# Loading the experts' biases last and choosing the last tiles inside the last turn

## The edit

The biases are loaded after all other constants by 6 transfers into free rows of other buffers (`w_2`, `xt`, `gT`, `trial`, `cmp`, `hb`), and rounded by 7 pairs of operations in turn 0: on ScalarE ahead of `gate_tanh.0`, on VectorE ahead of `gate_mul.2`. Row 0 of `w_2` is loaded after that. The 17 picks for the flush are made in turn `LAST` in the places that its table has for picks, ahead of which the list's lengths are copied to `tail`; the eight fills wait for `tail` alone, and the fetches for the scatters. The flush takes 27 tiles instead of 28, while its buffers and dummy rows keep 28 places. The tables that order the steps stay as they were.

```diff
-FLUSH_TILES = 28
+FLUSH_TILES = 27
+FLUSH_SLOTS = 28
...
-    if name == "pick" and at[0] >= PICKS_ALL and p == LAST:
-        return False
...
-                sp.wait_ge(s_wiped, 1)
-                for k, first in enumerate(BIASES):
-                    sp.dma_start(bias_f[0:1, first:first + I], a["b_13"][0:I, k // 4, k % 4:k % 4 + 1].rearrange("i o -> o i"),
-                                 allow_slow_non_contiguous=True).then_inc(s_bias, 16)
                 const(s_attn_const, gn[:, GN_IN, :], a["gn_wb"])
...
+                by_row = a["b_13"].rearrange("i c j -> (c j) i")
+                for row, k, n in bias_at:
+                    sp.dma_start(row[:, 0:n * I].rearrange("o (k i) -> o k i", i=I),
+                                 by_row[k:k + n, 0:I].rearrange("(o k) i -> o k i", o=1),
+                                 allow_slow_non_contiguous=True).then_inc(s_bias, 16)
...
             def before_experts():
-                sp.wait_ge(s_fill, 16 * FLUSH_TILES)
+                sp.wait_ge(s_set, SET_BIAS)
+                const(s_ffn_const, w_2[0:1, :].rearrange("i (e d) -> i e d", d=D), w_2_rows[0:1])
+                sp.wait_ge(s_fill, 16 * FLUSH_SLOTS)
...
             def fill(p, e):
-                sp.wait_ge(s_scat, scattered(PAIRS - 1))
                 sp.wait_ge(s_tail, 1)
...
                     if turn_is(p, FLUSH):
+                        sp.wait_ge(s_scat, scattered(PAIRS - 1))
                         sp.wait_ge(s_filler, 16 * E)
...
             def before_attention():
-                act.wait_ge(s_bias, 16 * len(BIASES))
-                act.wait_ge(s_set, SET_ZERO)
-                nc.scalar.activation(wZ[0:1, :], bias_f[0:1, :], ACT.Copy).then_inc(s_bhi, 1)
                 for i in range(ATTN_PIECES + FFN_STAGES, 2 * len(PIECES)):
                     split_piece(i)
...
+            def round_biases():
+                act.wait_ge(s_bias, 16 * len(bias_at))
+                act.wait_ge(s_set, SET_ZERO)
+                for row, first in bias_parts:
+                    nc.scalar.activation(wZ[0:1, first:first + row.shape[1]], row, ACT.Copy).then_inc(s_bhi, 1)
+
             def gate_tanh(p, c):
+                if turn_is(p, 0) and c == 0:
+                    round_biases()
...
             def before_flush():
-                nc.vector.tensor_copy(tail[:, :], heads[:, RUN, 0:E]).then_inc(s_tail, 1)
-                for k in range(PICKS_ALL, LAST_PICK + 1):
-                    choose_tiles(LAST, FLUSH, k).then_inc(s_top, 1)
+                pass
...
+            def biases_low():
+                dve.wait_ge(s_bhi, len(bias_parts))
+                for row, first in bias_parts:
+                    w = slice(first, first + row.shape[1])
+                    nc.vector.tensor_tensor(wZ[LO_ROW:LO_ROW + 1, w], row, wZ[0:1, w].bitcast(F32),
+                                            ALU.subtract).then_inc(s_set, 1)
+
             def gate_mul(p, c):
+                if turn_is(p, 0) and c == 2:
+                    biases_low()
...
                 if k >= PICKS_ALL:
-                    choose_tiles(p, p + 1, k).then_inc(s_top, 1)
+                    if turn_is(p, LAST) and k == PICKS_ALL:
+                        dve.wait_ge(s_top, top(p, k - 1))
+                        nc.vector.tensor_copy(tail[:, :], heads[:, RUN, 0:E]).then_inc(s_tail, 1)
+                    choose_tiles(p, FLUSH if turn_is(p, LAST) else p + 1, k).then_inc(s_top, 1)
```

More of the change, by code:

```diff
@@ L88 @@
 DUMMY = E * REGION
-DUMMY_ROWS = FLUSH_TILES * P
+DUMMY_ROWS = FLUSH_SLOTS * P
 TRASH = DUMMY + DUMMY_ROWS
@@ L258 @@
           if step[0] in ("x_in", "down", "turn_2") or step in (("embed", 1), ("attn_out", 1))]
-FLUSH_GROUPS = FLUSH_TILES // 2
-FLUSH_ROUNDS = FLUSH_TILES // XROUND
+FLUSH_GROUPS = (FLUSH_TILES + 1) // 2
+FLUSH_ROUNDS = FLUSH_SLOTS // XROUND
 def flush_order(behind):
@@ L400, in fusion_kernel @@
         every = sb("every", [P, P], BF16)
-        choose = sb("choose", [P, 2 * FLUSH_TILES + E * E + E])
+        choose = sb("choose", [P, 2 * FLUSH_SLOTS + E * E + E])
         keep = sb("keep", [P, 3 * CH])
@@ L492, in fusion_kernel @@
         s_set = sem("s_set")
-        s_wiped = sem("s_wiped")
         s_bias = sem("s_bias")
@@ L572, in fusion_kernel @@
         X1_HI = 4
-        TOK_CONSTS, ATTN_CONSTS, FFN_CONSTS = 6, 5, 11
+        TOK_CONSTS, ATTN_CONSTS, FFN_CONSTS = 6, 5, 12
         SET_ZERO = 4
         SET_TOK = 8
-        SET_ATTN = 11
-        SET_ALL = 18
+        SET_ATTN = 10
+        SET_BIAS = 17
+        SET_ALL = 24
         ROWS_PICK, ELEMENT_PICK = 39, 34
[L580 to L584, removed]
+        strict_f = hb_flat[:, PIECE:PIECE + P]
+        bias_at = [(w_2[0:1, :], 0, 2 * NE), (xt[:, :, :].rearrange("p a b -> p (a b)")[0:1, :], 18, 8),
+                   (gT[:, :, :].rearrange("p a b -> p (a b)")[0:1, :], 26, 5),
+                   (trial[:, :, :].rearrange("p a b -> p (a b)")[0:1, :], 31, 2), (cmp[0:1, :], 33, 2),
+                   (hb_flat[0:1, PIECE + P:], 35, 1)]
+        bias_parts = [(bias_at[0][0][:, 0:I], 0), (bias_at[0][0][:, I:2 * NE * I], I + E)]
+        bias_parts += [(row[:, 0:n * I], k * I + E) for row, k, n in bias_at[1:]]
+        J0 = FLUSH_SLOTS
         thresholds = choose[:, 0:J0]
@@ L589, in fusion_kernel @@
         RUN, HEAD, UPTO, BASE, STEP, CUT, PENDING, FULL = range(8)
-        spare = 3 * E * FLUSH_TILES
-        flush_small = qk_flat[:, spare:spare + 7 * FLUSH_TILES].rearrange("p (k n) -> p k n", n=FLUSH_TILES)
+        spare = 3 * E * FLUSH_SLOTS
+        flush_small = qk_flat[:, spare:spare + 7 * FLUSH_SLOTS].rearrange("p (k n) -> p k n", n=FLUSH_SLOTS)
         tail = flush_small[:, 2, 0:E].bitcast(I32)
@@ L655, in const @@
                 sp.dma_start(dst, src).then_inc(s_loaded, 16)
+            w_2_rows = a["w_2"].rearrange("(e i) d -> i e d", i=I)
             def load_piece(i):
@@ L696, in before_attention @@
                 const(s_ffn_const, gate_b[:, :], a["gate_b"].to_broadcast([P, E]))
-                const(s_ffn_const, w_2[0:I, :].rearrange("i (e d) -> i e d", d=D), a["w_2"].rearrange("(e i) d -> i e d", i=I))
+                const(s_ffn_const, w_2[1:I, :].rearrange("i (e d) -> i e d", d=D), w_2_rows[1:I])
                 const(s_ffn_const, w_2[I:I + 1, 0:D], a["b_2"][E:NE, :])
@@ L704, in before_attention @@
                 const(s_ffn_const, strict_f, a["c_strict"])
-                for j in range(FLUSH_TILES):
+                by_row = a["b_13"].rearrange("i c j -> (c j) i")
[3 more added lines that the diff above has]
+                                 allow_slow_non_contiguous=True).then_inc(s_bias, 16)
+                for j in range(FLUSH_SLOTS):
                     sp.dma_start(slots[DUMMY + j * P:DUMMY + (j + 1) * P, :], a["c_fill"]).then_inc(s_fill, 16)
             def before_experts():
-                sp.wait_ge(s_fill, 16 * FLUSH_TILES)
+                sp.wait_ge(s_set, SET_BIAS)
+                const(s_ffn_const, w_2[0:1, :].rearrange("i (e d) -> i e d", d=D), w_2_rows[0:1])
+                sp.wait_ge(s_fill, 16 * FLUSH_SLOTS)
             def before_flush():
@@ L1090, in _ @@
             dve.wait_ge(s_wlo, ATTN_PIECES)
-            nc.vector.memset(bias_f[0:1, I:I + E], 0.0).then_inc(s_wiped, 1)
             for i in range(ATTN_PIECES, ATTN_PIECES + FFN_STAGES):
@@ L1096, in before_attention @@
             def before_attention():
-                dve.wait_ge(s_bhi, 1)
-                nc.vector.tensor_tensor(wZ[LO_ROW:LO_ROW + 1, :], bias_f[0:1, :], wZ[0:1, :].bitcast(F32),
-                                        ALU.subtract).then_inc(s_set, 1)
                 for i in range(ATTN_PIECES + FFN_STAGES, 2 * len(PIECES)):
@@ L1115, in before_experts @@
                 nc.vector.memset(tile_e[:, :], 0).then_inc(s_set, 1)
-                dve.wait_ge(s_set, SET_ATTN + 4)
+                dve.wait_ge(s_set, SET_BIAS + 4)
                 nc.vector.memset(xtZ[0:DB, :].bitcast(U32), 0).then_inc(s_set, 1)
-                dve.wait_ge(s_set, SET_ATTN + 5)
+                dve.wait_ge(s_set, SET_BIAS + 5)
                 for row in (0, LO_ROW):
@@ L1245, in choose_tiles @@
                 scratch, tile_, e_of, row_of, _, _ = chosen(to)
-                n = FLUSH_TILES if turn_is(to, FLUSH) else TILES
+                n = FLUSH_SLOTS if turn_is(to, FLUSH) else TILES
                 dve.wait_ge(s_top, top(p, k - 1))
@@ L1389, in fate @@
                 product = place[:, 2, 0:n * E].rearrange("p (j e) -> p j e", e=E)
-                own = scratch[:, 2, 0:E * (FLUSH_TILES if turn_is(p, FLUSH) else TILES)].rearrange("p (j e) -> p j e", e=E)
+                own = scratch[:, 2, 0:E * (FLUSH_SLOTS if turn_is(p, FLUSH) else TILES)].rearrange("p (j e) -> p j e", e=E)
                 if a == 0:
@@ L1467, in before_experts @@
                 pe.wait_ge(s_set, SET_ALL)
-                pe.wait_ge(s_bhi, 1)
+                pe.wait_ge(s_bhi, len(bias_parts))
             def before_flush():
@@ L1773, in _tables @@
```

(2 more changed lines are left out.)

## The program it belongs to

```python
tokens = jnp.einsum('bpd,hd->bph', patches, W) + b        # embedding, D = 192
Q, K = _xpos(x @ Wq, 1.0), _xpos(x @ Wk, -1.0)            # 6 heads of 128
scores = jnp.einsum('bihd,bjhd->bhij', Q, K) * DQK ** (-0.5) * _decay_mask(T)[None]
out = jnp.einsum('bhij,bjhv->bihv', scores, V)            # group norm, then:
return normed * gate @ Wo
...
h1 = jnp.einsum('td,edh->teh', x, W1) + B1                # E = 8 experts, I = 96
h3 = jnp.einsum('td,edh->teh', x, W3) + B3
g = swiglu(h1 * h3)                                       # clipped at 7
per_expert = jnp.einsum('tei,eid->ted', g, W2) + B2
combine = jnp.einsum('tk,tke->te', w, jax.nn.one_hot(idx, E, dtype=w.dtype))   # K = 2
routed = jnp.einsum('ted,te->td', per_expert, combine)    # plus shared_ffn(xt, ...)
```

## The kernel as it stood

| what | value |
|---|---|
| measured, median of 3 | 2616.57 us |
| profiled execution: its time, its span | 2614.95 us, 2612.8 us |
| TensorE, VectorE, ScalarE, GpSimd busy | 86%, 60%, 61%, 50% |
| TensorE busy from 40 to 71 us, and from 2450 to 2472 us | 0.09 of 31 us, 5.77 of 22 us |
| the eight fill transfers ahead of the flush, issued from | 2449.97 us on, for 10.65 us |
| the flush's first fetches issued from | 2463.28 us |

### One profiled run, no edit

One profiled execution on the slowest core, in us unless ns is written; L12 is line 12 of the kernel. 1 busy time (PEld: TensorE's weight loads), 2 busy tenths in 40 slices (PEclk: granted clock), 3 DMA queues, 4 the chain that ended last, 5 costly groups with the idle time before them and its releaser, 6 DMA issues. The chain is left out here.

```text
span 2612.8 us, 50884 instructions
## 1 busy us (share of the span) xinstructions
PE 2240.2 (86%) x12896; PEld 1958.1 (75%) x12896; DVE 1580.7 (60%) x4994; ACT 1589.0 (61%) x3899; POOL 1312.1 (50%) x1155
## 2 busy tenths in 40 slices
PE   2789998989999899898999989989999989887554
PEld 1678787878888788787888778878888878776343
DVE  3556676666676666666666666666667667664221
ACT  3446666666666666666666766666666666664232
POOL 0344556655555555655555555655555554663233
PEclk7999999999999999999999999999999999997685
DMA  5301222222212222222212222222222222222222
GB/s 140 110 28 49 55 53 51 58 57 57 49 39 56 53 53 51 55 57 57 57 33 55 56 51 49 55 59 57 56 44 46 54 54 51 49 40 41 59 46 29
DMA packets 162217, 141.64 MB, mean 54 GB/s; under 512 B 20756, under 2 KB 155349, under 8 KB 162166
## 3 DMA queue, kind: packets, MB, share of 16 engines
q1 hardware_dynamic: 114310, 89.95, 12.8%
q0 software_dynamic: 47856, 51.08, 11.4%
HBM read 78.66 MB, written 66.01 MB: 55 GB/s over the span
## 5 line engine op out<-in xcount | busy, mean ns | idle before, releaser
L797 POOL TENSOR_TENSOR swap<-swap,rot_tab 128x458 f32<-128x458 f32 x384 | 452.0, 1219 | 225.0 <-ACT swap L921 218.5
L830 POOL DMA_INDIRECT slots<-x2row,index x254 | 251.9, 992 | 601.6 <-DVE heads L1379 472.5
L841 POOL DMA_INDIRECT out<-hb,tile_id x217 | 358.5, 1652 | 230.4 <-ACT hb L1049 98.5
L1166 DVE TENSOR_TENSOR qk<-psA,rot_tab 128x458 f32<-128x458 f32 x384 | 242.7, 632 | 214.4 <-ACT swap L921 207.6
L1173 DVE TENSOR_TENSOR qk<-qk,swap 128x458 f32<-128x458 f32 x384 | 275.9, 732 | 63.2 <-POOL swap L797 61.8
L920 ACT ACTIVATE swap<-psA 64x458 f32<-64x458 f32 x384 | 211.6, 551 | 127.7 <-DVE qk L1173 102.6
L1517 PE MATMUL psF<-w_tok,patch 128*128 128x192 f32 (+1 forms) x1536 | 257.0, 328 | 2.6 <-DMA patch<-in_patches 2.6
L1712 PE MATMUL psF<-w,gT 97*128 (+1 forms) x746 | 182.5, 366 | 86.4 <-ACT gT L1042 52.7
L1517 PEld LDWEIGHTS psF<-w_tok,patch 128*128 128x128 f32 (+1 forms) x1536 | 252.0, 178 | 3.0 <-DMA patch<-in_patches 2.9
L1481 PE MATMUL psA<-x1A_hi,wA_hi 128*128 128x458 f32 x480 | 198.6, 414 | 42.1 <-DMA w_o<-in_w_o 31.3
L1028 ACT ACTIVATE hb<-psF 128x384 f32<-128x384 f32 x202 | 94.3, 467 | 229.8 <-PE psF L1505 182.3
(11 more groups left out here) (241 smaller groups left out, 5970.6 us busy)
## 6 DMA issues: line engine op xcount, KB each, us to landing
patch<-in_patches SPq DMA_DIRECT2D x32, 1176.0 KB, 6.5
xt<-slots SPq DMA_DIRECT2D x245, 100.5 KB, 2.4
out<-hid SPq DMA_DIRECT2D x64, 96.0 KB
out<-hid SPq DMA_DIRECT2D x64, 75.8 KB
slots<-x2row,index POOLq DMA_INDIRECT x254, 2.6
slots<-in_c_fill SPq DMA_DIRECT2D x36, 100.5 KB, 2.5
out<-hb,tile_id POOLq DMA_INDIRECT x217, 3.6
hid<-in_txt SPq DMA_DIRECT2D x64, 24.0 KB
```

Of the source, the lines that this page charges most:

```text
L797: nc.gpsimd.tensor_tensor(s, s, rot_tab[:, k:k + 1, :].to_broadcast([P, 2, T]), ALU.mult).then_inc(s_sin, 1)
L830: nc.gpsimd.indirect_dma_start(slots, bass.IndirectOffsetOnAxis(ap=index[:, slot, c:c + 1], axis=0), x2row[:, c, :], None).then_inc(s_scat ...
L841: nc.gpsimd.indirect_dma_start(out_rows, bass.IndirectOffsetOnAxis(ap=tokens_of[:, j:j + 1], axis=0), hb[:, buffer_of(p, g), j % 2, :], No ...
L1166: nc.vector.tensor_tensor(qk[:, n, :].rearrange("p (b t) -> p b t", b=2), psA[:, n % 4, 0:TT].rearrange("p (b t) -> p b t", b=2), rot_tab[ ...
```

## Forecast, written ahead of the run

Bounds: TensorE's initial wait for its last constant, behind 36 bias transfers, and the flush's chain of adds. Gains 16.7 - 4 + 2.5 + 4.4 = 19.6 us gave 2597 us, range 2589 to 2605.

## On the chip

New time over old: 0.9955, so close to no change.

The changed kernel takes 2602.28 us (median of 13 runs, 2596.63 to 2608.86) where the kernel before takes 2615.18 us (median of 13, 2605.65 to 2618.92): 12.9 us less, a ratio of 0.9955 with a 95% interval from 0.9944 to 0.9966. The forecast was 2597 us.

A forecast was written before the change was run, and what follows sets the result against it.

The forecast's parts named there:

- The start: Kernel start: weight piece 7 is rounded at 40.24 us, not 56.98, moving the first projection 16.7 us earlier, to about 54 us.
- The cost of the biases' work: Turn 0, ahead of the gates: seven ScalarE copies and as many VectorE subtractions partly hide, costing 4 us.
- The way in which it might have ended slower: Turn 0 waits for 3,456 late single bias elements longer than the 24 us gained: about 2625 us; slower given 0.02.
- The flush's start: Flush: fetches go some 13 us earlier, but the first fate waits for the last turn's add; 2.5 us gained.
- One tile fewer: Flush, paced by adds of 4.36 us each from its first add on: dropping one tile takes away 4.4 us.

## Looking back

### Why the prediction was right in its direction and range, and too high in its gain

The forecast was 2597 us, between 2589 and 2605; measured were 2602.28 us. The time lies inside the range, but the gain is 12.9 us where 19.6 us were forecast. That the gain isn't smaller still is partly luck: the start came out 2 us better than forecast, for a reason that the forecast didn't have. The main cause of the gain is that 36 bias transfers, 22.9 us of issues, no longer stand ahead of the weights' last pieces; the first projection starts at 52.21 us instead of 70.92 us. The main cause of the shortfall is that turn 0 gives 9.5 us of these 18.7 us back.

- **The start: right, and 2 us too small.** The step was that piece 7 would be rounded as soon as ScalarE is free, 16.7 us earlier, with all that follows in its old order. It was rounded at 40.36 us instead of 56.98 us (16.6 us earlier), and the projection came 18.7 us earlier, since TensorE's last constant landed sooner behind that piece, too: 11.9 us from the rounding of piece 7 to the projection, 13.9 us before. That constant, `w_o`, was issued 17.1 us earlier (45.74 us instead of 62.83 us), and the projection started 6.5 us after its issue instead of 8.1 us. With the end of the change put back the kernel took 2608.74 us against 2616.65 us: the move of the biases, its cost in turn 0 included, is worth 7.9 us by the medians and 6.8 us by the ratio of the times.
- **The cost of the biases' work: this step failed.** It was charged with 4 us, the estimate for the seven copies alone, because turn 0 has no experts' work and part would hide. Hardly anything hid: of 3.5 us of copies and 5.0 us of subtractions 7.7 us came through. The seven copies stand ahead of the first gate and cost 3.4 us (the lead over the kernel before falls from 18.7 us at the first projection to 15.3 us), the seven subtractions stand ahead of the last gate's product and cost 4.3 us more (15.0 us of lead at the second gate's product, 10.7 us at the third), and the output projection that waits for the gates loses 1.5 us to the clock. 3.4 + 4.3 + 1.5 = 9.2 us, of 9.5 us lost. In another execution of such a start, with the end of the change put back, the embedding of the next pair took 11.09 us at a lower clock, and turn 0 lost 11.4 us. An engine with gaps elsewhere in a turn hides hardly anything of what is put between two steps of a chain that it hands on at once.
- **What the forecast left out: the next pair's patches.** They are issued by the same queue behind the biases and 28 fills, at 89.67 us (88.66 us before), though the first projection was 18.7 us earlier. The fills stood ahead of them before, too; the biases' six transfers took 14.6 us to issue, and two loads of rows of `b_2` ahead of these 5.47 us instead of 0.53 us. The embedding therefore waited 2.02 us and then took 9.61 us instead of 7.96 us. Beside the rounding that cost hardly anything: with the fills moved behind that load the embedding was on time, TensorE waited 7.04 us for the gates, and turn 1 began 0.4 us earlier. But without the rounding the patches held turn 0 almost as long: the kernel took 2599.89 us, only 2.4 us less by the medians (3.4 us by the ratios), where 5 to 6 us had been expected. With both taken away it took 2594.61 us, and turn 1 began 18.8 us ahead of the kernel before. Two holds lay side by side, and each hid most of what taking the other away would give.
- **The way in which it might have ended slower: not seen.** It had the biases' 3,456 single elements land so late that turn 0 waits for them. ScalarE never waited for them: their last issue ends at 70.87 us and the first copy starts at 96.27 us, right behind another step. What was slow was their issue, and the patches behind it paid, not the biases. The Trainium skill's page "DMA: Bandwidth & Descriptors", in "Rules for kernel authors", says that a transfer whose last dimension isn't contiguous becomes one descriptor per element. The traces agree: in the kernel before, from 26 to 49 us, with the 36 bias transfers and almost nothing else on the queue, the profile counts 3,809 packets under 512 bytes for the 3,456 elements; in the kernel after it counts 3,605 from 56.3 to 71 us.
- **The flush's start: right in kind, and 1.6 us too large.** The step was that the fetches could go early but the first `fate` (VectorE's step that takes weights and row numbers out of the fetched tiles) waits for the last turn's last add, so that about 2.5 us are left of it. The fetches started at 2445.26 us instead of 2463.28 us, and the `fate` had waited 20.19 us for that add. The stretch from the last turn's first store to the flush's first add went from 64.4 to 63.5 us: 0.9 us. The stretch from that store to the last turn's third add grew by 1.1 us, from 26.05 to 27.18 us. I put that down to the picks between the last tiles' vector steps, but it isn't shown: over all eight traces it is 26.2 to 27.3 us with the picks there and 26.1 and 26.5 us without, which overlap. From the third to the seventh add it takes 17.39 us instead of 18.06 us, without the fills beside it (17.2 to 17.5 us in the six traces like it, 17.8 and 18.1 us in the two with the fills there), and the flush's first add comes 18.9 us behind that instead of 20.3 us. With the flush's picks and fills moved forward, but 28 tiles and the biases in their old place, the kernel took 2610.32 us against 2610.18 us, so this part is worth nothing that the times show.
- **One tile fewer: right.** 4.4 us were forecast from 4.36 us per add. The flush's adds took 113.16 us instead of 117.63 us, 4.5 us less, and the kernel before with the whole end of the change took 2605.79 us where it took 2610.32 us with the same end but 28 tiles. That is 4.5 us for the tile.

Put together, 18.7 - 9.5 + 0.9 + 4.5 = 14.6 us, where the two profiles are 12.25 us apart: in the loop the lead goes from 9.2 to 6.9 us. No step of the loop was changed, and the lead doesn't fall at one place but goes up and down by about 1 us from turn to turn. With the end of the change alone, whose loop is the old one, the last turn's first store comes at 2420.99 us against 2424.19 us, and with the moved picks alone at 2425.37 us. With the end of the change put back, the lead even grew in the loop, from 7.5 to 10.6 us. So 2 or 3 us between two single executions say nothing; whether a part of it is real in the medians stays open.

### What to carry to other kernels

A transfer that is moved to the end of a queue of issues is still ahead of what the loop issues next: look up which load stands behind it, and at what time that was issued before and would be now. Work moved "into a turn with room" costs nearly its full length when it stands between the steps of a chain, here 7.7 of 8.5 us; room on an engine counts only at the place in its order where it waits for nothing that others wait for. And when one hold is taken away and little comes back, look for a second that ends at about the same time before the first is called cheap: here taking away the late patches alone gave 0.4 us at turn 1, the rounding alone 2.5 us, and both together 9.6 us.

### What the runs showed of the hardware

Large element-wise transfers held up the queue that issues them, and not in the order of their size. Before, 36 transfers of 96 elements took 22.93 us to issue, 0.64 us each, hardly more than a plain load (0.4 to 0.6 us). In six, the first of 1,728 elements took 0.95 us, the next, of 768, 3.39 us, that of 480 4.91 us, and even that of 96 elements 1.82 us. In the five traces with the six transfers, that of 768 elements took 2.8 to 5.5 us and all six 14.4 to 15.9 us. I read it as waiting for what was issued before; no run here takes that apart. It isn't a matter of single elements alone: the two loads of rows of `b_2` ahead of the biases, which are contiguous, took 4.6 to 5.6 us in these five traces and 0.53 to 0.55 us in the three others. What differs ahead of them is the load of `w_2` in 95 rows instead of 96; that this is the reason isn't shown. For all 3,456 elements the issue went from 22.9 us to 14.6 us, so six transfers instead of 36 saved only a third.

A short pause cost TensorE its clock. Busy times and granted clock of the kernel after, from the profile's table of windows (start and end, length; busy time and instructions of TensorE, its weight loads, VectorE, ScalarE and GpSimd; granted clock, DMA share, GB/s):

```profile
94.00:96.00 2.00, 0.22 (x2) 0.00 (x0) 0.50 (x3) 0.21 (x1) 1.09 (x1) 1.00 0.67 211
96.00:98.00 2.00, 1.76 (x5) 1.76 (x6) 0.00 (x0) 2.00 (x4) 0.00 (x0) 0.50 0.00 0
98.00:100.00 2.00, 2.00 (x9) 2.00 (x9) 0.00 (x0) 2.00 (x6) 0.00 (x0) 0.65 0.00 0
100.00:102.00 2.00, 2.00 (x15) 2.00 (x14) 0.64 (x2) 2.00 (x5) 0.64 (x1) 1.00 0.00 0
...
108.00:110.00 2.00, 0.00 (x0) 0.00 (x0) 1.94 (x7) 0.00 (x0) 0.99 (x1) 0.91 0.01 3
110.00:112.00 2.00, 1.95 (x6) 1.96 (x7) 1.14 (x10) 0.00 (x0) 0.70 (x1) 0.50 0.68 176
```

TensorE was busy up to 94.2 us. After the 2.02 us wait for patches the granted clock is 0.50, the lower level of 1.2 GHz, and it is back at 1.00 by 100 us; the embedding takes 9.61 us instead of 7.96 us. After the 4.19 us wait ahead of the output projection it is 0.50 again, and the projection takes 5.64 us instead of 4.17 us. The Trainium skill's page "TensorE: Matmul & The Clock Gate", in "HAM oscillation — how this bites in real kernels", tells of a kernel whose matmuls start at the half clock after every wait for a transfer. The first of the two waits agrees with it; the second was for the gates and not for a transfer. The length of the wait alone doesn't decide it: with nearly all of the rounding left out, a wait of 1.99 us behind the output projection left the clock at 1.00, and with the end of the change put back, one of 1.90 us ahead of the embedding was followed by 0.50.
